# Which weight units are cast ahead: every second unit of experts 2 to 14 instead of all units of every second expert

### Which function is being tuned?

```python
h = relu(flat @ shared_w1 + shared_b1); shared_out = h @ shared_w2 + shared_b2     # 2 shared experts
vals, idx = top_k(sigmoid(flat @ centroids.T) + bias, 4)                           # 4 of 16 experts per token
# for each of the 16 routed experts: w1 is 2048 x 1408, w2 is 1408 x 2048, fp32
yj = relu(flat @ w1 + b1) @ w2 + b2
rout += yj * gating[:, j]
out = layernorm(flat + shared_out + rout)
```

### What does the change do?

The list of units that are cast ahead is another one. Its length stays 173, and it still begins with eight units of the shared experts and all 22 of expert 0. Behind them, instead of all units of experts 2, 4, 6, 8, 10 and 14 and the w2 units of expert 12, it has the even w1 units and the odd w2 units of each of experts 2 to 14: 11 per expert. Experts 1 and 15 have none, as before. (A weight's second index is 2 plus the expert's number; `FCH` is 11 and `NR` 16.)

```diff
-PRE_EXPERTS = (0, 2, 4, 6, 8, 10, 14)
-PRE_HALF = 12
 def pre_units():
     units = [("w1", s, fc) for s, fc in GROUPS[1]] + [("w2", s, fc) for s, fc in GROUPS[1]]
-    for e in PRE_EXPERTS:
-        units += [("w1", 2 + e, u) for u in range(FCH)] + [("w2", 2 + e, u) for u in range(FCH)]
-    units += [("w2", 2 + PRE_HALF, u) for u in range(FCH)]
+    units += [(kind, 2, u) for kind in ("w1", "w2") for u in range(FCH)]
+    for e in range(2, NR - 1):
+        units += [("w1", 2 + e, u) for u in range(0, FCH, 2)] + [("w2", 2 + e, u) for u in range(1, FCH, 2)]
     return units
```

### What did one profiled run look like?

One profiled execution on the slowest core, in us unless ns is written; L12 is line 12 of the kernel. 1 busy time (PEld: TensorE's weight loads), 2 busy tenths in 40 slices (PEclk: granted clock), 3 DMA queues, 4 the chain that ended last, 5 costly groups with the idle time before them and its releaser, 6 DMA issues.

```text
span 2595.8 us, 36225 instructions; the slowest of 8 cores (2565.0 to 2595.8 us)
## 1 busy us (share of the span) xinstructions
PE 2152.0 (83%) x13097; PEld 1196.9 (46%) x13327; DVE 834.7 (32%) x1484; ACT 582.0 (22%) x898; POOL 378.9 (15%) x583
## 2 busy tenths in 40 slices
PE   5899999999998679779778888888978777686895
PEld 3555656646556335334344444454535334242431
DVE  0244444444444343562101011123111104344346
ACT  0043334434343355101011111110101001010115
POOL 1010110110111000001121212121212212101110
PEclk9999999999999889899989989999989899798997
DMA  9599999999999999996899999999999989979995
GB/s 158 84 114 119 120 115 120 119 121 119 116 117 119 181 138 172 159 118 133 198 177 263 180 243 207 253 202 242 206 223 229 171 202 195 255 195 216 171 230 219
DMA packets 119581, 448.70 MB, mean 173 GB/s; under 512 B 16692, under 2 KB 17204, under 8 KB 113744
## 3 DMA queue, kind: packets, MB, share of 16 engines
q0 software_dynamic: 80208, 300.15, 76.8%
q1 hardware_dynamic: 39168, 145.71, 17.8%
HBM read 653.61 MB, written 145.23 MB: 308 GB/s over the span
## 4 chain that ended last, share of the span: by engine, by line
DMA 58%; PE 30%; issue 5%; DVE 4%; ACT 2%; POOL 1%; DVEq 0%; POOLq 0%; SPq 0%; ACTq 0%
DMA wpre<-w1x 14%; DMA ar<-w2x 12%; DMA wpre<-w2x 11%; DMA ar<-w1x 8%; PE PP L1313 6%; DMA ar<-y_scr 6%; PE PP L1349 6%; PE PP L923 3%; PE PP L747 3%; PE PP L945 2%; PE PP L366 2%; PE PP L347 2%; DMA ar<-wqkv 1%; DMA ar<-wo 1%; DMA ar<-xT 1%
## 5 line engine op out<-in xcount | busy, mean ns | idle before, releaser
L1313 PE MATMUL PP<-ar 128*128 128x256 bf16 (+1 forms) x2816 | 388.6, 298 | 104.9 <-DMA ar<-w1x 64.3
L1349 PE MATMUL PP<-ar 128*128 128x512 bf16 x1352 | 360.5, 401 | 35.9 <-DMA ar<-w2x 28.7
L1313 PEld LDWEIGHTS PP<-ar 128*128 128x128 bf16 x2816 | 282.9, 102 | 206.9 <-issue 124.5
L506 ACT COPY ar<-PP 128x1024 bf16<-128x1024 bf16 (+1 forms) x192 | 153.3, 799 | 453.5 <-PE PP L495 453.5
L366 PE MATMUL PP<-ar 128*128 128x256 bf16 x2048 | 241.5, 273 | 0.0
L347 PE MATMUL PP<-ar 128*128 128x512 bf16 x992 | 236.6, 381 | 5.1 <-DMA ar<-wqkv 3.6
L961 DVE SCALAR_TENSOR_TENSOR ar<-PP,ar 128x512 f32<-128x512 f32 x256 | 167.7, 687 | 224.8 <-PE PP L945 203.7
L1229 DVE COPY ar<-PP 128x960 bf16<-128x960 bf16 x96 | 55.9, 598 | 562.1 <-PE PP L1220 556.5
L945 PE MATMUL PP<-ar 128*128 128x512 bf16 x664 | 190.9, 401 | 54.2 <-DVE ar L961 35.2
L1349 PEld LDWEIGHTS PP<-ar 128*128 128x128 bf16 x1408 | 131.2, 101 | 225.8 <-issue 105.4
L465 DVE TENSOR_REDUCE st_sb<-PP 128x1 f32<-128x256 f32 (+7 forms) x128 | 173.6, 1356 | 127.0 <-PE PP L459 113.2
(11 more groups left out here) (137 smaller groups left out, 1830.1 us busy)
## 6 DMA issues: line engine op xcount, KB each, us to landing
ar<-wpre SPq DMA_DIRECT2D x173, 512.0 KB
ar<-w1x POOLq DMA_DIRECT2D x117, 512.0 KB
ar<-w2x POOLq DMA_DIRECT2D x106, 512.0 KB
wpre<-w2x POOLq DMA_DIRECT2D x92, 512.0 KB, 24.1
wpre<-w1x POOLq DMA_DIRECT2D x81, 512.0 KB, 25.1
ar<-y_scr SPq DMA_DIRECT2D x64, 512.0 KB
ar<-wqkv POOLq DMA_DIRECT2D x24, 1024.0 KB
ar<-xT POOLq DMA_DIRECT2D x8, 1024.0 KB
```

Source lines behind the costliest of these rows:

```text
L506: lambda e: e.copy(dst, tb[:, 0:nbl * 128].rearrange("p (kb n) -> p kb n", n=128)), "ac", 1)
L1313: m = sb.either("tensor", j, *[[(lambda e, dc=dc, w=w, bank=bank, cols=cols: e.matmul(psum_bank(bank)[:, 0:cols], w[:, dc * 128:(dc + 1) * ...
L1349: m = sb.mm((lambda e, fc=fc, w=w, po=po, t=t, dn=dn, end=end: e.matmul(psum_bank(2 * t + dn), Hr(fc)[:, t * 128:(t + 1) * 128], w[:, po * ...
```

### How fast was the old version?

| | |
|---|---|
| median of 3 runs | 2590.29 us (2578.64 to 2772.13) |
| the profiled execution's own time | 2597.42 us |
| its span, slowest core | 2595.8 us |
| TensorE matmul busy | 2152.0 us, 83% |
| mean granted TensorE clock, core 2 | 0.935 |
| DMA moved | 448.70 MB, mean 173 GB/s |
| loads from `wpre` | 173 x 512 KB |
| casting loads from `w1x` and `w2x` | 117 + 106, 512 KB written each |

### What happened to the run time?

The edit hardly moved the run time (-0.36%).

The changed kernel takes 2578.09 us (median of 20 runs, 2571.65 to 2712.17) against 2591.45 us for the kernel before (2577.16 to 2777.5). The ratio is 0.9964, 95% interval 0.9947 to 0.9982: faster by 0.4%, clear of noise and far from 2%. The profiled execution took 2585.98 us; its slowest core, core 1, had a span of 2584.4 us.

A forecast was written before the change was run, and what follows sets the result against it. Weight transfers were taken to set the pace in the routed experts. Regained idle DMA time of 14 to 20 us, less 5 to 10 us in filled experts, gave about 10 us net: 2578 us, range 2545 to 2604.

The forecast's parts named there:

- TensorE's waits for casts: In routed experts loading fp32 weights through the casting queue: 103.6 us, 4% of the run; read alone, up to 4% gain.
- One price in it: Casting queue: 6.6 us per MB written, about 3.5 us for a unit of 0.52 MB.
- where idle time would come back: From 1380 to 2080 us only idle DMA time comes back: 2 to 3% of 700 us, 14 to 20 us.
- Shorter and more frequent waits: With casts and prepared units mixed in the routed experts, TensorE's waits get shorter and more frequent; no separate size given.
- The loss in filled experts: Fill matmuls of experts 3, 7 and 11 make TensorE the slower one while the ring is full: 5 to 10 us lost.
- The way to the slow side: Expert 13's prepared loads queue on SyncE behind combine loads; starved ring and idle DMA cost 20 to 30 us, near 2610 us.

### Why was the prediction right in its time and wrong in its place?

A word on the terms: a prepared unit was cast to bf16 ahead and is cheap to load, any other is cast while it is loaded; the units go through a ring of eleven slots, nine from expert 12 on; fill are matmuls of the shared experts woven in; the DMA share is the mean busy share of a core's 16 DMA engines, and missing DMA time is what it lacks to 1, summed over an interval, as a mean of the eight cores.

**The total.** The prediction was 2578 us, a gain of about 10 us, within 2%. Measured were 2578.09 us and a ratio of 0.9964 (0.9947 to 0.9982), 9 us of 2591.45. The core of the argument held: the list moves the same 173 units and the same bytes (300.15 and 145.71 MB in the two queues, before and after), the DMA engines set the pace through most of the routed experts (share 0.98 to 1.02), and so most of TensorE's waits for casts were not there to be won: 105.7 us before and 89.4 after, as means of eight cores. (The prediction counted 103.6 us on one core and left out 18.8 us there in fill matmuls.) One price in it is too high: it takes 6.6 us per MB and so 3.5 us per unit for a cast from the average of the whole software queue, which also carries the casts ahead, gathers and scatters; the casting stretch with 183 GB/s at share 1.02 gives about 2.9 us. The argument does not hang on it.

**The main cause of the gain is one hole in the DMA work, in expert 12.** The old list gave expert 11 no prepared unit and prepared only the w2 half of expert 12, so 33 casts stood in a row, with 11 cheap loads behind. TensorE starved on the casts (10.69 of 20 us busy on the slowest core), then the 11 cheap units took the slots, GpSimd asked for no cast for 42.45 us, and the DMA share fell to 0.65 and 0.72. As a mean over the cores 13.1 us of DMA time were lost from 2040 to 2160 us; after the change it is 1.0. With only expert 12 spread the kernel ran at 0.9945 (0.9921 to 0.9969) of the time before and that loss was gone (-0.9 us); with only experts 13 and 14 spread it stayed (14.2 us) and the ratio was 0.9989 (0.996 to 1.0017). Making one run of 44 casts and one of 44 prepared units elsewhere cost 0.66% (1.0042 to 1.009) and opened a new hole of 18.2 us. Idle DMA time is what is lost. What exactly opens the hole in expert 12 is argued and not shown: GpSimd's pause is not enough, since it pauses 53 to 69 us behind the 22 casts of each of experts 3, 5, 7 and 9, where no missing time adds up, and the run of 33 alone is not enough either. With the w1 units of expert 12 prepared in place of its w2 units the run only moved half an expert, yet the hole there vanished (-2.8 us), and later on nothing can be seen to come back (20.1 us missing from 2160 to 2300 us, 19.7 with expert 12 spread and 16.4 before). The mean of the cores' spans fell by 9.4 us, against 11.0 with expert 12 spread. A smaller ring that meets casts for w1 is a rival that these runs leave standing.

**The failed step: where idle time would come back.** The prediction put 2 to 3% of idle DMA time, 14 to 20 us, into 1380 to 2080 us, where it had a stretch at 0.94 and a longer one at 0.98. As a mean over the cores there is none: the missing time from 1380 to 2040 us was -2.8 us before, since low stretches alternate with stretches at 1.03. The ring of eleven slots and the 22 prepared units with their scatters and gathers filled nearly all of each gap between casting experts. Spreading experts 2 to 11 alone gave 1.0016 (0.998 to 1.0052), nothing. The hole that the change closed lay at 2100 to 2140 us, just behind the interval that was looked at (a second one, 16.4 us from 2160 to 2300 us, stayed: 17.2 after), though the list of units could have led to it, since expert 12 is the one expert of which half the units are prepared, behind 33 casts. The 14 to 20 us were not where they were put, 12.1 us came from a place that the prediction did not look at, and its loss of 5 to 10 us is not borne out either; that the sum of about 10 us came out is luck.

**Shorter and more frequent waits: no.** They became fewer and longer: 49 waits per core before and 26 after, with a mean length of 2.2 and 3.5 us. Why the waits gather on w1 (73.8 of 96.4 us on the slowest core) was not tested.

**The loss in filled experts: a trace of it.** The prediction took off 5 to 10 us, because fill matmuls in experts 3, 7 and 11, sized for casting experts, would make TensorE the slower one there while the ring is full. After the change that is seen at the end of expert 7: from 1780 to 1800 us the mean share falls to 0.87 and 2.7 us are missing (1.0 us more in the 20 us before), while TensorE is busy throughout, as on core 3:

```profile
1780.00:1800.00 20.00, 20.00 (x120) 10.23 (x117) 7.49 (x12) 2.31 (x5) 8.82 (x11) 1.00 0.89 195
```

No hole is seen at the fills of experts 3 and 11. So the mechanism is there, and what it costs in idle DMA time is smaller than was put down. The time itself does not settle it. From ScalarE's first activation of expert 0 to its first of expert 12 the full change took 829.4 us and experts 2 to 11 spread alone 820.7, against 813.7 to 824.9 in the five kernels with the old list up to there (one profiled execution each); spreading experts 2 to 11 alone came out at a ratio of 1.0016, with an interval that includes 1.

**The way to the slow side did not come.** Expert 13's prepared loads do queue on SyncE with the combine loads, yet with experts 12 to 14 spread the kernel took 0.995 (0.9925 to 0.9974) of the time before, and with 13 and 14 spread alone 0.9989 (0.996 to 1.0017).

**What stays open.** Whether spreading experts 13 and 14 gains a little (0.9989, interval across 1). Whether spreading experts 2 to 11 costs a little: experts 12 to 14 alone gave 0.995 (0.9925 to 0.9974) and the full change 0.9964 (0.9947 to 0.9982), which the intervals do not tell apart. And why moving the run of 33 half an expert later still gained 0.27% (0.9948 to 0.9998).

### What carries over to other kernels?

When a transfer-bound stage mixes dear and cheap loads through a ring, its time is close to the sum of the transfers plus the holes. Look for the stretches where the DMA share falls while the compute engine is busy, see which loads stand in the plan there, and change the mix at that spot alone: here one expert out of thirteen gave nearly the whole gain. Alternation that the ring bridges (22 dear units, then 22 cheap ones) cost nothing that could be measured, and evening it out gained nothing. A pause of the issuing engine is not yet a hole: what counts is whether the other queue has work for that time. Before a wait of the compute engine is counted as a gain, sum the missing DMA time over whole cycles and over all cores, not over single low stretches.

### What did the runs show of the hardware?

Mixing the two queues evenly gave no extra throughput. Before, a casting stretch moved 183 GB/s at share 1.02 and a prepared one 299 at 0.94; at full share that is 179 and 318, and equal amounts of both give 2 / (1/179 + 1/318) = 229 GB/s. The mixed stretches of the kernel after moved 229 and 232, at shares of 1.01 and 1.02. This leaves aside the gathers and scatters that run in the same stretches, so it is an estimate. The Trainium skill says, in "Trainium Kernel Development and Optimization", section Key Constraints, that DMAs issued from the different engines run on the same 16 DMA engines and interleave, and that issuing from several at once only saves the sequencer's issue time. These stretches agree with that rule: 229 worked out for queues that take turns, 229 and 232 measured with both at work.
